# Clearing the record table of a graph kernel: fewer tiles ahead of the scatters, the rest spread out, and an early scatter of zeros

### Which function is being tuned?

```python
h = relu(layernorm(x))
msg = (h @ W_lin + b_lin)[dst] + (edge_attr @ W_edge + b_edge)   # layer 1, per edge
x = x + relu(segment_sum(msg, src, N))

h = relu(layernorm(x))                                           # layer 2: two normalised convolutions
w = concat(edge_weight, ones(N)); deg = segment_sum(w, src_with_loops, N)
dinv = where(deg > 0, rsqrt(deg), 0); norm = dinv[row] * w * dinv[col]
h = relu(segment_sum(norm * (h @ W1)[col], row, N) + b1)
h = segment_sum(norm * (h @ W2)[col], row, N) + b2
x = x + h
```

### Which lines change?

ACT zeroes four tiles ahead of the scatters. SP zeroes one tile at each of its twelve refills of the first units. ACT zeroes the last nine tiles from `zeros`, in four pieces to a partition, at chunks 5, 13 and 21 of the builds of tiles 0, 1 and 2. The loads of x, and the weights behind them, are issued after the first rows to scatter to are known (`first_meta`). POOL scatters 128 rows of zeros into `table`, a tensor that the sorted path does not use, before the first real scatter, and waits until they have landed.

```diff
--- before.py
+++ after.py
@@ -159,6 +159,8 @@
         list_pads = sem("list_pads")
         zeros_set = sem("zeros_set")
         first_meta = sem("first_meta")
+        warm_rows = sem("warm_rows")
+        warm_done = sem("warm_done")
         pads_set = sem("pads_set")
         pos_ready = sem("pos_ready")
         meta_kept = sem("meta_kept")
@@ -174,6 +176,7 @@
         spread_set = sem("spread_set")
         zeros_first = sem("zeros_first")
         zeros_mid = sem("zeros_mid")
+        zeros_late = sem("zeros_late")
         zeros_rest = sem("zeros_rest")
         rec_zero = sem("rec_zero")
         bias_sum = sem("bias_sum")
@@ -255,13 +258,15 @@
         FIRST = 3
         EARLY = (FIRST + 1) * UNIT
         PARTS = ((0, EARLY), (EARLY, C))
-        ZFIRST, ZMID, MIDDLE = 6, 15, 8
+        ZFIRST, ZMID, ZLATE, MIDDLE = 4, 10, 16, 8
         G = 5
         PAIRS = [(c, min(C, c + 5 * G)) for c in range(0, C, 5 * G)]
         PIECE = 5
         WEIGHED = range(2, TC, 3)
         BY_ACT = TC - len(WEIGHED)
         STORES = 4
+        ZERO_AT = (5, 13, 21)
+        assert T == ZLATE + 3 * len(ZERO_AT)
         LOADS = ((0, 6), (6, TC))
         EDGE_ADDS = (4, 8, 12, 16, 20)
         FROM = 3
@@ -330,11 +335,17 @@
             eng.dma_start(records[t * P * TC:(t + 1) * P * TC, :].rearrange("(p j) r -> p j r", p=P),
                           rec[:, NREC - 1, :, :]).then_inc(done, 16)
 
+        def zero_more(eng, t):
+
+            at = records[t * P * TC:(t + 1) * P * TC, :].rearrange("(p j) r -> p (j r)", p=P)
+            eng.dma_start(at.rearrange("p (a r) -> p a r", a=4),
+                          zeros[:, 0:TC * REC // 4].unsqueeze(1).broadcast_to([P, 4, TC * REC // 4])).then_inc(zeros_rest, 16)
+
         def all_zeroed(eng):
 
             eng.wait_ge(zeros_first, 16 * ZFIRST)
             eng.wait_ge(zeros_mid, 16 * (ZMID - ZFIRST))
-            eng.wait_ge(zeros_rest, 16 * (T - ZMID))
+            eng.wait_ge(zeros_late, 16 * (ZLATE - ZMID))
 
         @block.sync
         def _(sp):
@@ -371,9 +382,9 @@
                     sp.wait_ge(scattered[k], (n + 1) * 16 * STG)
                     stage_edges(n + 1, k)
                     stage_meta(n + 1, k)
-                    for t in range(zeroed, min(T, zeroed + 2)):
-                        zero_tile(sp, t, zeros_mid if t < ZMID else zeros_rest)
-                    zeroed = min(T, zeroed + 2)
+                    zero_tile(sp, zeroed, zeros_mid if zeroed < ZMID else zeros_late)
+                    zeroed += 1
+            assert zeroed == ZLATE
 
             sp.wait_ge(pos_ready, 2)
             fast = sorted_fits(sp)
@@ -522,6 +533,14 @@
                         ap=stage[0:n, k, c, REC:ROW].bitcast(I32), axis=0),
                     in_=stage[0:n, k, c, 0:REC], in_offset=None).then_inc(scattered[k], 16)
 
+            pool.iota(slotI[:, 0, :], [[0, 1]], base=0, channel_multiplier=1).then_inc(warm_rows, 1)
+            pool.wait_ge(zeros_set, 1)
+            pool.wait_ge(warm_rows, 1)
+            pool.indirect_dma_start(
+                out=table[:, :], out_offset=bass.IndirectOffsetOnAxis(ap=slotI[:, 0, :], axis=0),
+                in_=zeros[:, 0:D], in_offset=None).then_inc(warm_done, 16)
+            pool.wait_ge(warm_done, 16)
+
             pool.wait_ge(zeros_first, 16 * ZFIRST)
             pool.wait_ge(first_meta, 1)
             for n in range(FIRST):
@@ -543,7 +562,8 @@
 
                 pool.wait_ge(zeros_mid, 16 * (ZMID - ZFIRST))
                 scatter_units(FIRST, MIDDLE)
-                pool.wait_ge(zeros_rest, 16 * (T - ZMID))
+                pool.wait_ge(zeros_late, 16 * (ZLATE - ZMID))
+                pool.wait_ge(zeros_rest, 16 * (T - ZLATE))
                 scatter_units(MIDDLE, UNITS - 1)
                 for k in range(NSTG):
                     pool.wait_ge(stage_in[k], UNITS * 32 - 16 + (16 if k == NSTG - 1 else 0))
@@ -572,8 +592,9 @@
             act.wait_ge(rec_zero, 1)
             for t in range(ZFIRST):
                 zero_tile(act, t, zeros_first)
+            act.wait_ge(pads_set, 2)
+            act.wait_ge(first_meta, 1)
             act.dma_start(x_sb[:, 1:T, :], x[NR:N, :].rearrange("(t p) f -> p t f", p=P)).then_inc(x_in, 16)
-            act.wait_ge(pads_set, 2)
             act.dma_start(x_sb[OFF:P, 0, :], x[0:NR, :]).then_inc(x_in, 16)
             act.dma_start(wl[:, :], W_lin).then_inc(weights_in, 16)
             act.dma_start(w1[:, :], W1).then_inc(weights_in, 16)
@@ -657,6 +678,8 @@
 
                             act.wait_ge(row_summed, t + 1)
                             act.wait_ge(edge_added, t + 1)
+                        if isinstance(q, int) and q == 0 and m < 3 and j in ZERO_AT:
+                            zero_more(act, ZLATE + m * len(ZERO_AT) + ZERO_AT.index(j))
                         if j % 4 == 3 and j // 4 < STORES and not first:
                             store_row(*before_, j // 4)
                         if j == TC - 1:
```

### What does the profiler show before the change?

One profiled execution on the slowest core, in us unless ns is written; L12 is line 12 of the kernel. 1 busy time (PEld: TensorE's weight loads), 2 busy tenths in 40 slices (PEclk: granted clock), 3 DMA queues, 4 the chain that ended last, 5 costly groups with the idle time before them and its releaser, 6 DMA issues.

```text
span 908.9 us, 19755 instructions
## 1 busy us (share of the span) xinstructions
PE 823.0 (91%) x5447; PEld 618.6 (68%) x5447; DVE 529.5 (58%) x2141; ACT 474.9 (52%) x1903; POOL 426.6 (47%) x431
## 2 busy tenths in 40 slices
PE   5676699999989999888898979998999999999997
PEld 3235488899878988778787868985555556555554
DVE  7988789999879978777777867855000004000002
ACT  1102799999979979777777867862010002000001
POOL 1777767777777777777777777300000000000000
PEclk9855699999989999998888988998999999999999
DMA  8699757476656676655556554465888886888872
GB/s 317 175 358 357 227 154 210 146 197 200 170 160 190 190 184 172 190 175 165 166 165 170 181 152 155 157 217 192 310 305 294 311 310 213 302 311 301 302 262 71
DMA packets 158781, 199.65 MB, mean 220 GB/s; under 512 B 118270, under 2 KB 125357, under 8 KB 152274
## 3 DMA queue, kind: packets, MB, share of 16 engines
q1 hardware_dynamic: 129032, 138.31, 48.2%
q10 hardware_dynamic: 16330, 45.80, 13.7%
q0 software_dynamic: 13312, 14.48, 5.3%
HBM read 118.83 MB, written 78.68 MB: 217 GB/s over the span
## 4 chain that ended last, share of the span: by engine, by line
PE 39%; POOL 24%; issue 15%; DMA 11%; DVE 8%; SPq 3%; POOLq 0%; ACT 0%; DVEq 0%; ACTq 0%
PE acc L986 29%; POOL records L520 24%; DMA records<-stage 6%; DMA stage<-metaX 5%; PE acc L915 1%; PE acc L876 1%; PE acc L792 1%; PE acc L858 1%; DVE arena L1124 1%; PE acc L793 1%; PE acc L920 1%; SPq L358 1%; DVE arena L1063 1%; DVE z_sb L1378 1%; DVE stats L1141 1%
## 5 line engine op out<-in xcount | busy, mean ns | idle before, releaser
L520 POOL DMA_INDIRECT records<-stage x416 | 422.3, 1015 | 149.7 <-issue 119.9
L915 PE MATMUL acc<-ohw,ohd 128*128 128x128 f32 (+1 forms) x1300 | 278.2, 297 | 0.0
L986 PE MATMUL acc<-arena,ohd 128*128 128x447 f32 (+1 forms) x700 | 265.4, 541 | 3.8 <-DVE x_sb L1357 3.8
L676 ACT ACTIVATE arena<-acc 128x256 f32<-128x256 f32 (+1 forms) x625 | 239.4, 383 | 54.2 <-PE acc L920 40.2
L1235 DVE TENSOR_SCALAR ohd<-iotaD,rec 128x128 f32<-128x128 f32 x650 | 203.0, 312 | 82.8 <-PE acc L920 45.0
L920 PE MATMUL acc<-rec,ohs 128*128 128x66 f32 x1300 | 229.6, 260 | 0.0
L986 PEld LDWEIGHTS acc<-arena,ohd 128*128 128x128 f32 x700 | 133.5, 191 | 134.6 <-issue 134.4
L915 PEld LDWEIGHTS acc<-ohw,ohd 128*128 128x128 f32 x1300 | 209.5, 201 | 0.0
L920 PEld LDWEIGHTS acc<-rec,ohs 128*128 128x128 f32 x1300 | 208.0, 202 | 0.3
L630 ACT ACTIVATE ohw<-ohs,rec 128x128 f32<-128x128 f32 x450 | 182.6, 406 | 27.3 <-DVE ohs L1236 27.1
L1236 DVE TENSOR_SCALAR ohs<-iotaF,rec 128x128 f32<-128x128 f32 x650 | 194.8, 300 | 0.3
(11 more groups left out here) (179 smaller groups left out, 448.3 us busy)
## 6 DMA issues: line engine op xcount, KB each, us to landing
arena<-wmat SPq DMA_DIRECT2D x50, 1562.5 KB, 7.1
wmat<-arena ACTq DMA_DIRECT2D x72, 390.5 KB
rec<-records SPq DMA_DIRECT2D x25, 680.0 KB, 4.8
records<-rec SPq DMA_DIRECT2D x19, 884.0 KB, 6.7
stage<-in_edge_attr_dram SPq DMA_DIRECT2D x103, 128.0 KB
wmat<-arena ACTq DMA_DIRECT2D x24, 391.0 KB
records<-stage POOLq DMA_INDIRECT x416
records<-rec ACTq DMA_DIRECT2D x6, 884.0 KB, 8.9
```

Source lines behind the costliest of these rows:

```text
L520: pool.indirect_dma_start(out=records[:, :], out_offset=bass.IndirectOffsetOnAxis(ap=stage[0:n, k, c, REC:ROW].bitcast(I32), axis=0), in_= ...
L676: act.activation(rows[:, par, :, at:at + n], work[j % 2][:, 0:2 * P].rearrange("p (m n) -> p m n", m=2)[:, :, 0:n], ACT.Copy)
L915: pe.matmul(b[:, P:P + n], ohd[:, s, :], ohw[:, s, P - n:P], start=True, stop=(j < TC - 1), skip_group_check=True)
L986: mm = pe.matmul(acc[:, to:to + n], hslot[:, k, :], wslot[:, k, at:at + n], start=first, stop=False, skip_group_check=True)
```

### What were the times without the change?

| what | before |
|---|---|
| time, median of 3 runs | 911.02 us (907.25 to 915.6) |
| the profiled execution, its span | 910.87 us, 908.9 us |
| busy share of the span | PE 91%, DVE 58%, ACT 52%, POOL 47% |
| the scatters (L520) | 416, 1015 ns mean, 422.3 us busy; idle before them 149.7 us, of it "issue" 119.9 us |
| chain that ended last, by engine | PE 39%, POOL 24%, issue 15%, DMA 11%, DVE 8% |
| last load of a record tile on that chain | 559.90 us, 3.28 us |
| POOL's sequencer reads the flag (L317) | from 89.32 us, 1.11 us |
| zeroing from `rec` | 6 issues by ACT, 19 by SP, 884 KB each |

### What happened to the run time?

New time over old: 1.0092, so slower.

| what | before | after |
|---|---|---|
| time, median of 10 runs each | 910.75 us | 919.59 us (916.86 to 922.13) |
| ratio | | 1.0092, 95% interval 1.0072 to 1.0113 |
| span of the profiled execution | 908.9 us | 916.4 us |
| last scatter (the 416th) begins | 576.03 us | 584.87 us |

What follows compares the result with a forecast made beforehand. The prediction took POOL's 416 scatters, about 1.3 us each nearly without pause, to bound the kernel where the change acts. Gains 0.8 + 2.2 less 0.5 gave 2.5 us: 911.0 to 908.5 us, range 901 to 914.

Steps and rivals of the forecast that it cites:

- 0.5 us for the nine tiles: First builds: nine tiles of 884 KB fill the DMA engines; full engines had not stopped POOL at 50 to 70 us; 0.5 us lost.
- The other side: Three builds: small pieces hold up ScalarE's queue and refills, POOL pauses 2 us or more a unit, near 916 us; slower 0.06.
- The flag as a gate: 49th scatter waits for DVE's flag at 89.29 us; it starts about 91.2 in place of 92.01, so 0.8 us kept.
- The early scatter as a remedy: POOL's start: zeros scattered while idle pay the first scatter's 3.45 us surplus; with a start near 24.7 us, some 4.5 us.
- The pause of 2.51 us: POOL before 115.73 us: SyncE issues seven tiles fewer before the flag, refills come sooner, most of the pause goes; 2.2 us gained.
- The prediction's premise: Where the change acts, the chain of waits runs through POOL's 416 scatters; zeros, stores and builds have slack.

### Why was the prediction wrong?

**The main cause.** The nine tiles of zeros that ScalarE now writes during the first three builds are what makes the kernel slower: 919.59 us in place of 910.75 us. Without them, all else of the change kept, it took 912.22 us, a ratio of 1.0009 (0.9993 to 1.0024) to the kernel before, against 1.0092 with them; put alone into the kernel before they made it 918.35 us, a ratio of 1.0075 (1.0049 to 1.0102). While they are written the DMA engines are full, and GpSimd's scatters, which set the end, depend on prompt refills of their four stage buffers by SyncE. Between 105 and 160 us the DMA share went from 0.70 to 0.98; the last load of a refill landed 7.5 us after its issue in the mean, in place of 3.4 us; SyncE came to the refill for scatter 81 13.0 us after the refill before it, in place of 8.9 us; and POOL paused 4.45 us ahead of scatter 81 and, for a load that took 15.45 us in place of 4.00 us, 6.13 us ahead of scatter 97. Of these 10.6 us, 0.6 us are gaps that stand ahead of any two scatters; less the 1.4 us by which POOL had been ahead, and 0.2 us by which the scatters between were shorter, that leaves it 8.4 us late at scatter 97. It was 8.84 us late at the last. That the nine tiles are the cause is shown; by how much through their bytes and by how much through the number of their pieces or their issues is not: nine DMAs of as many pieces at the same points, of 16 bytes and 0.07 MB in all, with every tile zeroed early, took 915.83 us, a ratio of 1.0070 (1.0044 to 1.0096), in four runs from 910.92 to 918.17 us.

**The step that failed: 0.5 us for the nine tiles.** The prediction saw that they would fill the engines, and took from the stretch at 50 to 70 us, full before the change too, that full engines do not stop POOL. The term was some 7.6 us (1.0092 less 1.0009, of 911 us). The share did not tell how late a load comes: at 1.03 in the early stretch the refills' last loads landed 5.2 us after their issue in the mean and 6.7 us at most, at 0.98 between 105 and 160 us 7.5 us in the mean and 15.45 us at most. The two stretches also differ in what SyncE does. In the early one it runs straight-line code with nothing to issue but refills and zeros, and no pause of POOL shows there. In the later one it goes through a loop with branches, register reads and loads of whole record tiles, and POOL already paused 2.51 us in it before. Two stops of SyncE at branches of that loop, 3.90 and 0.79 us before, took 5.13 and 3.16 us with the nine tiles, and 3.80 and 0.81 us again without them. The Trainium skill, "DMA: Bandwidth & Descriptors", section "Issuing engines are not separate DMA queues", says that DMAs of scalar, sync and gpsimd run on the same 16 engines and interleave; the trace agrees, as SyncE's loads took twice as long to land while ScalarE's zeros ran. For a taken branch whose target is not yet fetched the Trainium skill, "Runtime: NRT & Kernel Launch", section "Instruction fetch mechanics", tells of a fetch by DMA that holds up the sequencer. A packet of the profile's instruction queue begins in each of the two stops, at 123.14 and 127.43 us, which fits; that the stops are such fetches is argued and was not tested.

**The form of the zeros was not priced.** The prediction counted tiles of 884 KB and mentioned small pieces only as a way to a slower end. The same bytes written in rows of 7072 bytes took 913.42 us, a ratio of 1.0035 (1.0021 to 1.0050): some 5.2 us of the loss come with the cut into pieces of 1768 bytes, and some 2.4 us, hardly clear of the noise, with the bytes. With the rows SyncE's two stops took 3.37 and 1.01 us, and loads still landed 6.5 us after their issue. Four pieces occupied an engine for 352 ns, one row for 289 ns, which is part of it; whether the rest lies in how the engines turn between queues, or in the issues, stays open: with nine DMAs of as many pieces as the changed kernel's at the same points, but of 512 bytes and 29% of the bytes, and every tile zeroed early, the kernel took 914.36 us, a ratio of 1.0042 (1.0022 to 1.0063), where 911 to 914 us had been expected if the engines' time is what counts, and 916 to 921 us if the count of pieces or the issues do.

**The other side was named.** The prediction gave pauses of 2 us or more in each of three units of 16 scatters, and 916 us, as the strongest way to a slower end. That came true in kind and went further: two pauses of 4.45 and 6.13 us, and 919.59 us, outside the range of 901 to 914 us. That the result, 0.92% slower, still lies within 1%, which had 0.84, is luck: this chance was meant for a small gain. The range was too narrow for a term that rested on one comparison.

**The flag as a gate: right, but nothing was kept.** The prediction kept 0.8 us of a 4.5 us earlier start at scatter 49, the first one that waits for VectorE's flag; it came 0.52 us later instead, at 92.53 us, after a pause of 3.90 us. Its 91.2 us left 1.9 us from the flag at 89.29 us to the scatter; in the changed kernel this way took 2.58 us, of which the read of the flag was 1.18 us, and before the change 2.72 us. So even with the flag at 89.29 us some 0.1 us was to be gained. The flag itself was 0.66 us later: a burst of 25 VectorE instructions began 0.22 us later and took 0.60 us longer beside the earlier scatters. After, and below before:

```profile
26.00 4.70 DVE L1086 TENSOR_SCALAR arena<-shiB 128x352 bf16<-128x352 bf16 x25
```

```profile
25.78 4.10 DVE L1063 TENSOR_SCALAR arena<-shiB 128x352 bf16<-128x352 bf16 x25
```

**The early scatter as a remedy: the reason was not borne out.** The first scatter's 4.41 us, 3.45 us more than a later one's, were put down to its being the first, so that a scatter of zeros ahead of it would pay the surplus. The surplus did go, and the second scatter began 3.70 us ahead of before (26.86 against 30.56 us) where 4.5 us had been forecast; but with the late tiles alone, and no early scatter, the first scatter took 1.15 us. In the kernel before it began at 25.85 us, 0.07 us behind the start of that burst, and ended 0.4 us behind the burst's end at 29.88 us; in the changed kernel and in the runs with parts of the change it began 0.4 us ahead of the burst. Nothing ahead of the first scatter differs between the kernel before and the one with the late tiles alone: its edge rows landed at 24.91 us in the one profiled execution and at 23.29 us in the other, so the surplus may come and go from one execution to the next.

**The pause of 2.51 us: right, but of no use.** The prediction expected most of this pause of POOL ahead of scatter 65 to go. With seven tiles fewer on SyncE's queue ahead of the flag it went, and with SyncE zeroing all of them again it came back as 2.78 us. A lead of POOL was not kept to the end either: with four late tiles, one in a build, POOL was 4.95 us ahead of before at scatter 121, and the time was 912.07 us, as before. The prediction's premise, that what starts or restarts POOL earlier moves the end, did not hold there; why the later scatters took longer stays open.

### What carries over to other kernels?

Work that is moved into a stretch because its DMA engines have room must be priced by what then waits for a DMA there, not by the bytes: one tile of 884 KB in each of four builds took the share to 0.74 and cost nothing that could be measured, three in each of three builds took it to 0.98 and cost some 7.6 us. That a full stretch did no harm elsewhere is no evidence, unless the same loads with the same slack run in it. Try constants in longer rows: here the same bytes in a quarter of the pieces gave back two thirds of the loss.

### What did the hardware show that was not expected?

A scatter that began 0.07 us behind a burst of 25 bf16 VectorE instructions took 4.41 us, to 0.4 us behind the burst's end; begun 0.4 us ahead of the burst, the first took 0.96 to 1.15 us, those beside the burst 0.95 to 0.96 us, and the burst 4.70 us in place of 4.10 us. The Trainium skill, "GPSIMD Engine Reference", section "Key points", says that GpSimd shares its SBUF interfaces with VectorE, with contention when VectorE's instructions run in a two-port mode or have two inputs in SBUF; the two durations fit it, but no run was made to test it. Beside a burst of 17 VectorE instructions with two bf16 inputs (12.06 us, from 62.33 us) the scatters of the kernel before took 1.13 to 1.44 us.

Nine DMAs of 16-byte pieces, 0.07 MB in all, came with a DMA share of 0.88 between 105 and 160 us, in place of 0.65 without them, although the pieces themselves occupied an engine for 9 ns each; ScalarE's stores of 3124 bytes beside them took 180 ns in place of 130 ns.
